# Another order of score groups, exponentials, transposes and expert tiles inside the attention steps

**Profile.** The page is one execution under the profiler, slowest core; times in us unless marked ns, Lnnn a source line. Parts: engine busy times, 40 slices in busy tenths (PEclk is TensorE's granted clock), DMA queues, the critical chain, the costliest instruction groups (busy, mean ns, idle before and its releaser), DMA issues.

```text
span 939.0 us, 20705 instructions
## 1 busy us (share of the span) xinstructions
PE 768.2 (82%) x7024; PEld 532.7 (57%) x7024; DVE 710.7 (76%) x2067; ACT 757.8 (81%) x1068; POOL 471.5 (50%) x629
## 2 busy tenths in 40 slices
PE   2665699878978779998899999989999899885753
PEld 2522356656655556676666666666677676662321
DVE  6698978868558476776878789684858879779596
ACT  3296868768979678897899999989989989687890
POOL 1037843358888863443557667654444535334220
PEclk9577789889989889999999999999999999897795
DMA  6991143435565555555576757756566758650121
GB/s 169 353 302 39 44 121 102 116 95 164 158 165 168 157 153 161 152 148 139 155 211 186 214 153 227 209 163 186 162 207 200 226 171 238 184 182 9 49 87 45
DMA packets 110520, 149.51 MB, mean 159 GB/s; under 512 B 15744, under 2 KB 60928, under 8 KB 110416
## 3 DMA queue, kind: packets, MB, share of 16 engines
q1 hardware_dynamic: 101552, 129.95, 48.8%
q0 software_dynamic: 8864, 18.24, 5.5%
HBM read 115.68 MB, written 37.19 MB: 163 GB/s over the span
## 4 chain that ended last, share of the span: by engine, by line
PE 32%; DVE 24%; ACT 16%; POOL 14%; issue 9%; DMA 4%; SPq 1%; DVEq 0%
POOL rows_in L599 7%; PE ps_hid L848 7%; ACT probs L626 6%; PE ps_misc L836 6%; PE ps_y L715 6%; ACT probs L634 5%; ACT hT L660 4%; POOL probs L576 4%; PE ps_score L700 3%; POOL rows_out L607 2%; PE ps_misc L723 2%; PE ps_misc L775 2%; PE ps_misc L830 2%; DVE xn_half L1219 1%; DMA rows_out<-o_row,xs 1%
## 5 line engine op out<-in xcount | busy, mean ns | idle before, releaser
L626 ACT ACTIVATE probs<-ps_score 128x1024 f32<-128x1024 f32 x320 | 326.0, 1057 | 58.9 <-PE ps_score L700 58.6
L576 POOL TENSOR_SCALAR_AFFINE_SELECT probs<-probs 128x512 f32<-128x512 f32 (+1 forms) x320 | 182.6, 595 | 252.8 <-ACT probs L634 252.2
L634 ACT ACTIVATE probs<-probs 128x2048 f32<-128x2048 f32 (+1 forms) x128 | 302.8, 2366 | 1.5
L660 ACT ACTIVATE hT<-ps_hid,w_t 128x128 f32<-128x128 f32 x596 | 173.8, 400 | 78.8 <-PE ps_hid L848 77.2
L607 POOL DMA_INDIRECT rows_out<-o_row,xs x149 | 150.4, 1009 | 135.9 <-DVE o_row L1175 107.7
L715 PE MATMUL ps_y<-probs,v_aug 128*32 128x512 f32 (+3 forms) x2048 | 179.3, 471 | 24.9 <-POOL probs L576 24.7
L848 PE MATMUL ps_hid<-xsT,w_t 128*128 128x128 f32 x1192 | 166.9, 285 | 9.1 <-ACT hT L660 6.2
L836 PE MATMUL ps_misc<-w_t,hT 128*128 128x128 f32 x1192 | 166.2, 285 | 2.6 <-DVE o_row L1171 2.6
L836 PEld LDWEIGHTS ps_misc<-w_t,hT 128*128 128x128 f32 x1192 | 159.0, 206 | 3.6 <-DVE o_row L1171 3.1
L848 PEld LDWEIGHTS ps_hid<-xsT,w_t 128*128 128x128 f32 x1192 | 153.1, 201 | 11.9 <-issue 8.7
L700 PE MATMUL ps_score<-qT,kT 64*128 64x512 bf16 (+3 forms) x1024 | 120.6, 318 | 46.7 <-ACT probs L626 41.3
(11 more groups left out here) (125 smaller groups left out, 863.8 us busy)
## 6 DMA issues: line engine op xcount, KB each, us to landing
w_t<-w_b SPq DMA_DIRECT2D x149, 320.0 KB, 3.5
w_t<-w_b SPq DMA_DIRECT2D x149, 258.0 KB, 3.1
rows_in<-w_t SPq DMA_DIRECT2D x38, 258.0 KB, 4.3
xs<-rows_in SPq DMA_DIRECT2D x149, 64.5 KB, 3.1
space<-rows_out SPq DMA_DIRECT2D x16, 512.0 KB, 4.8
x_res<-in_x SPq DMA_DIRECT2D x16, 256.0 KB, 3.8
out<-xn_half SPq DMA_DIRECT2D x16, 256.0 KB, 2.8
rows_out<-o_row,xs POOLq DMA_INDIRECT x149
```

The costliest lines, as they stand in the source:

```text
L576: nc.gpsimd.affine_select(out=part, in_=part, compare_op=ALU.is_ge, fill=0.0, base=0, pattern=[[0, n] for n in part.shape[1:-1]] + [[1, P] ...
L626: nc.scalar.activation(probs[g % 2][:, k * SLOT:(k + 1) * SLOT], ps_score[(SLOTS * g + k) % 2][:, :], ACT.Tanh, scale=1.0 / (CAP * HD ** 0 ...
L634: nc.scalar.activation(v, v, ACT.Exp, scale=CAP).then_inc(exp_done, 1)
L660: last = nc.scalar.activation(hT[m % T_RING][:, c * P:(c + 1) * P], ps_hid[:, c * P:(c + 1) * P], ACT.Relu, bias=w1_t[m % W_RING][:, F + c ...
```

**Starting point.**

| what | kernel before |
|---|---|
| median of three runs | 940.13 us |
| profiled execution, its own time | 940.71 us |
| its span in the profile | 939.0 us |
| TensorE (PE), matmuls busy | 768.2 us, 82% |
| ScalarE (ACT) busy | 757.8 us, 81% |
| VectorE (DVE) busy | 710.7 us, 76% |
| GpSimd (POOL) busy | 471.5 us, 50% |
| mean granted TensorE clock | 0.911 of full |
| tanh L626 / exp L634 / ReLU L660, busy | 326.0 / 302.8 / 173.8 us |
| chain that ended last, by engine | PE 32%, DVE 24%, ACT 16%, POOL 14%, issue 9%, DMA 4% |

**Reference program.**

```python
xn = layernorm(x)                                   # x: (16, 512, 128)

# attention: 16 heads of 8, 4 key/value heads
q, k = rope(rms_norm(xn @ w_q)), rope(rms_norm(xn @ w_k))
v = xn @ w_v
scores = tanh(q @ k.T / sqrt(8) / 50) * 50          # causal mask follows
attn = (softmax(scores) @ v) @ w_o

# feed-forward: 8 experts (128 -> 512 -> 128), two of them per token
logits = xn @ Wr.T + br
top_v, top_i = top_k(logits, 2);  w = softmax(top_v)
ffn = layernorm(xn + sum_j w_j * (relu(xn @ W1[i_j].T + b1) @ W2[i_j].T + b2)) * gamma + beta

out = x + attn + ffn
```

**Modification.**

`SLOT_STEPS` lets the second part's tiles run over steps 22 to 44 instead of 22 to 45, and the third part's over 45 to 57 instead of 46 to 57. Inside each of the four steps the parts stand in another order; no part is added or taken away, and all shapes, buffers and loads remain.

```diff
--- before.py
+++ after.py
@@ -49,7 +49,7 @@
 NEWTON = 11
 
 
-SLOT_STEPS = (7, 22, 46, 58)
+SLOT_STEPS = (7, 22, 45, 58)
 SCATTER_STEPS = [(2, 6), (11, 21), (29, 42)]
 COMBINE_AT = {29 + 2 * c: c for c in range(4)} | {47 + 3 * k // 2: 4 + k for k in range(8)} | {60 + k: 12 + k for k in range(4)}
 EARLY_MOVES = {0: [("zero", 1)], 2: [("tables",)], 4: [("zero", 2)]}
@@ -102,18 +102,18 @@
     def s(k):
         return ("scores", b, g, k)
 
-    return ((("normalise_x", b + 1), s(0), s(1), "slot", s(2), "slot", ("exp", b, 0, 0),
-             ("x_transpose", b + 1), s(3), ("pv", b - 1, 3, 0), "slot", s(4), ("pv", b - 1, 3, 1), "slot", ("exp", b, 0, 1),
-             ("qkv", b + 1, 0), ("qkv", b + 1, 1), "slot"),
-            (("qk_rms", b + 1, 0), s(0), s(1), "slot", ("y_transpose", b - 1, 1), ("qk_rms", b + 1, 1), s(2), "slot",
-             ("qk_rms", b + 1, 2), ("exp", b, 1, 0), s(3), ("qk_rms", b + 1, 3), "slot", ("pv", b, 0, 0), s(4), "slot",
-             ("exp", b, 1, 1), ("qk_rms", b + 1, 4), ("pv", b, 0, 1)),
-            (("split", b + 1, 0), s(0), s(1), "slot", ("y_tok", b - 1), s(2), ("split", b + 1, 1), "slot", ("exp", b, 2, 0),
-             s(3), ("split", b + 1, 2), "slot", ("pv", b, 1, 0), s(4), "slot", ("split", b + 1, 3),
-             ("exp", b, 2, 1), ("out_proj", b - 1), ("pv", b, 1, 1), "slot"),
-            (s(0), s(1), "slot", ("k_transpose", b + 1), s(2), "slot", ("exp", b, 3, 0),
-             ("q_transpose", b + 1, 0), s(3), ("y_transpose", b, 0), ("q_transpose", b + 1, 1), "slot", ("pv", b, 2, 0),
-             ("q_transpose", b + 1, 2), s(4), "slot", ("q_transpose", b + 1, 3), ("exp", b, 3, 1), ("pv", b, 2, 1)))[g]
+    return ((("normalise_x", b + 1), s(0), s(1), "slot", s(2), "slot", ("exp", b, 0, 0), ("x_transpose", b + 1),
+             ("pv", b - 1, 3, 0), s(3), "slot", s(4), ("pv", b - 1, 3, 1), "slot", ("exp", b, 0, 1), ("qkv", b + 1, 0),
+             "slot", ("qkv", b + 1, 1),),
+            (("qk_rms", b + 1, 0), s(0), ("y_transpose", b - 1, 1), s(1), ("qk_rms", b + 1, 1), "slot", s(2),
+             ("qk_rms", b + 1, 2), s(3), "slot", "slot", ("qk_rms", b + 1, 3), ("exp", b, 1, 0), ("pv", b, 0, 0), s(4),
+             "slot", ("exp", b, 1, 1), ("pv", b, 0, 1), ("qk_rms", b + 1, 4),),
+            (("split", b + 1, 0), s(0), s(1), "slot", ("y_tok", b - 1), s(2), ("split", b + 1, 1), "slot",
+             ("split", b + 1, 2), ("exp", b, 2, 0), s(3), "slot", ("pv", b, 1, 0), "slot", ("split", b + 1, 3), s(4),
+             ("exp", b, 2, 1), ("out_proj", b - 1), ("pv", b, 1, 1), "slot",),
+            (s(0), s(1), "slot", ("k_transpose", b + 1), ("exp", b, 3, 0), ("q_transpose", b + 1, 0), s(2), "slot", s(3),
+             ("y_transpose", b, 0), ("pv", b, 2, 0), ("q_transpose", b + 1, 1), "slot", ("q_transpose", b + 1, 2), s(4),
+             ("exp", b, 3, 1), ("q_transpose", b + 1, 3), ("pv", b, 2, 1), "slot",))[g]
 
 
 def make_order():
```

**Effect.** The kernel now needs 1.6% less time.

The changed kernel took 928.73 us, the median of five runs (924.08 to 930.86), beside 942.9 us for the kernel before in its five runs (939.57 to 947.33): ratio 0.9836, 95% interval 0.9807 to 0.9866, so about 15 us faster.

What follows compares the result with a forecast made beforehand. With ScalarE and TensorE nearly full in the middle, only ScalarE's idle time could be won. 940.1 us less 3.5 for the second part's sooner end and 5 for the new orders gave about 932 us, range 922 to 943 us.

Steps and rivals of the forecast that it cites:

- ScalarE and TensorE are both full in the middle, and only ScalarE's idle time can be won: From 350 to 700 us: ScalarE busy 315.81, TensorE 324.42 of 350 us; only ScalarE's idle time, there and around, is winnable.
- The fourth step gains since the long exponentials cover a tile's products: Fourth step: first exponential before group 2, last tile behind the second, so ReLUs find products done; part of 5 us.
- the 0.3 us: Attention steps: expected saving out of 1.8 us idle a step, in half to all steps, 5 us in sum.
- The sooner end of the second part saves 3.5 us: Step 47: without the wait for stores the weight load goes out 3 to 4 us sooner; 3.5 us off the end.
- The rival: Fourth step: TensorE's next tile waits, 0.7 us in each of 16 steps, ending at 947 us; slower by over 1%: 0.15.
- The first and third steps hardly change, the second gains: First three steps' orders: second does tanh of groups 2 and 3 and a ReLU before its first exponential; part of 5 us.
- The end behind 850 us stays: Kernel's end, behind 850 us: claimed to stay as it was, no saving counted.

**Why the prediction was right in direction and short in size.**

**The main cause.** The gain comes from the fourth attention step, the one that also transposes the next sequence's queries. With this step's new order alone the kernel took 927.16 us beside 945.57 us, 0.9819 of its time before (0.977 to 0.9868), as much as the whole change with 0.9836 (0.9807 to 0.9866); the whole change with only this step put back took 0.9951 (0.9921 to 0.998). ScalarE in one such step of the kernel before (start us, us, what, idle time before it and what ended it):

```profile
634.99 1.95 ACT L626 ACTIVATE probs<-ps_score 128x1024 f32<-128x1024 f32 x2
636.79 1.18 ACT L660 ACTIVATE hT<-ps_hid,w_t 128x128 f32<-128x128 f32 x4
637.79 1.09 ACT L626 ACTIVATE probs<-ps_score 128x1024 f32<-128x1024 f32 x1
638.70 1.99 ACT L634 ACTIVATE probs<-probs 128x2048 f32<-128x2048 f32 x1
640.50 1.10 ACT L626 ACTIVATE probs<-ps_score 128x1024 f32<-128x1024 f32 x1
641.69 1.14 ACT L660 ACTIVATE hT<-ps_hid,w_t 128x128 f32<-128x128 f32 x4
643.57 1.02 ACT L626 ACTIVATE probs<-ps_score 128x1024 f32<-128x1024 f32 x1 [0.74 <-PE ps_score L700]
645.61 1.14 ACT L660 ACTIVATE hT<-ps_hid,w_t 128x128 f32<-128x128 f32 x4 [1.02 <-PE ps_hid L848]
646.62 2.78 ACT L634 ACTIVATE probs<-probs 128x3072 f32<-128x3072 f32 x1
649.28 1.04 ACT L626 ACTIVATE probs<-ps_score 128x1024 f32<-128x1024 f32 x1
```

And the same step of the changed kernel:

```profile
626.08 1.95 ACT L626 ACTIVATE probs<-ps_score 128x1024 f32<-128x1024 f32 x2
627.89 1.18 ACT L660 ACTIVATE hT<-ps_hid,w_t 128x128 f32<-128x128 f32 x4
628.89 1.98 ACT L634 ACTIVATE probs<-probs 128x2048 f32<-128x2048 f32 x1
630.69 2.00 ACT L626 ACTIVATE probs<-ps_score 128x1024 f32<-128x1024 f32 x2
632.99 1.14 ACT L660 ACTIVATE hT<-ps_hid,w_t 128x128 f32<-128x128 f32 x4 [0.30 <-PE ps_hid L848]
634.00 1.04 ACT L626 ACTIVATE probs<-ps_score 128x1024 f32<-128x1024 f32 x1
635.08 2.76 ACT L634 ACTIVATE probs<-probs 128x3072 f32<-128x3072 f32 x1
637.79 1.14 ACT L660 ACTIVATE hT<-ps_hid,w_t 128x128 f32<-128x128 f32 x4
638.81 1.96 ACT L626 ACTIVATE probs<-ps_score 128x1024 f32<-128x1024 f32 x2
```

From first tanh to next first tanh it is 649.28 - 634.99 = 14.29 us before and 638.81 - 626.08 = 12.73 us after. In the old order the last tile's ReLU stands ahead of the second exponential. All five score groups had their tanh by 644.59, so this exponential of 2.78 us could have run; but it stands behind the ReLU, and ScalarE sat idle 1.02 us. The new order puts it in that gap and does the ReLU at 637.79 with no wait.

The 0.74 us before the fifth tanh was a wait for its scores. TensorE in the same two steps, from the second tile's first product (L848) to the scores of the fifth group (L700), in the kernel before and in the changed kernel:

```profile
640.60 1.06 PE L848 MATMUL ps_hid<-xsT,w_t 128*128 128x128 f32 x8
641.58 1.07 PE L715 MATMUL ps_y<-probs,v_aug 128*32 128x512 f32 x8
642.58 0.62 PE L775 MATMUL ps_misc<-ident_b,q_rows 128*128 128x128 bf16 x8
643.13 0.39 PE L700 MATMUL ps_score<-qT,kT 64*128 64x128 bf16 x4
...
631.90 1.06 PE L848 MATMUL ps_hid<-xsT,w_t 128*128 128x128 f32 x8
632.79 0.61 PE L775 MATMUL ps_misc<-ident_b,q_rows 128*128 128x128 bf16 x8
633.33 0.39 PE L700 MATMUL ps_score<-qT,kT 64*128 64x128 bf16 x4
```

In the old order a product with the values (L715) stands between them, and the scores begin 2.53 us behind the tile's product; in the new order that product comes before the tile, and they begin 1.43 us behind it. The wait is gone, and the second tile's ReLU waits 0.30 us instead. The last tile's move alone brought 0.66 us in this step, the rest of the new order alone 0.76 us; for the whole kernel they brought 0.9951 (0.993 to 0.9972) and 0.9922 (0.9892 to 0.9952). How much of the rest is owed to the earlier first exponential and how much to the earlier product with the values is not shown.

So the exponential that stood ready waited 1.02 us behind the blocked ReLU. The Trainium skill, page "PSUM — Partial Sum Buffer", section "Engine vs sequencer instructions", states that the queues of ScalarE, VectorE and GpSimd are strict FIFO. This case's trace agrees, with the 1.02 us.

Point by point:

- *ScalarE and TensorE are both full in the middle, and only ScalarE's idle time can be won: held.* ScalarE's busy time stayed (757.8 and 758.1 us), and its wait for the experts' first product between 150 and 850 us fell from 77.2 to 62.3 us. Over attention steps 8 to 57 it had 14.1 us less idle time, and these steps took 13.4 us less.
- *The fourth step gains since the long exponentials cover a tile's products: held in mechanism, too small in size.* The new orders were put at 5 us, as some 0.3 us out of a mean idle time of 1.8 us a step. The fourth step alone was worth 1.57 us in each clean turn (one without a longer wait), 17 us in the run with it alone (945.57 times 0.0181). So the mis-sized term is the 0.3 us, for which no row was given, and with it the even spread over the steps: of the 94.4 us that ScalarE was idle in steps 8 to 57, the twelve fourth steps held 44.8 us and the twelve third steps 6.2 us. A clean fourth step had 1.76 us, no more than the mean, but lost 1.57 us of them, nearly all and not a sixth. The sum was loose too: 0.3 us in half to all of the 52 steps that were counted would be 8 to 16 us and not 5. Reading one fourth step's timeline would have shown both waits with the operations that could fill them.
- *The sooner end of the second part saves 3.5 us: wrong.* With it alone the kernel took 1.0028 of its time (0.9997 to 1.0058). In step 47 of the kernel before the queue did wait for the last stores before the picked rows, but the loads run ahead of use, and the ReLU behind the late weights lost little:

```profile
699.42 1.14 ACT L660 ACTIVATE hT<-ps_hid,w_t 128x128 f32<-128x128 f32 x4 [1.44 <-PE ps_hid L848]
```

It waited 1.44 us, where such a ReLU in other fourth steps waited 1.02. So the late load cost some 0.4 us; the 3 to 4 us by which it went out late is not what the end paid. Step 47 did become shorter with the sooner end alone, 14.30 us instead of 16.68, but it then has three tiles instead of four, and steps 44 and 48 have four instead of three and took 14.53 us each instead of 12.26 and 12.25. So in its trace what was won in one place was paid in another, and step 33, also with a fourth tile, took 17.68 us, 5 us more.
- *The rival, that the last ReLU behind the second exponential holds up TensorE's next tile for 0.7 us: did not happen.* Moving the last tile there alone was faster, 0.9951 (0.993 to 0.9972). In its trace the clean first steps behind such a step (32, 44 and 48) took 12.37 us instead of 12.26, so about 0.1 us was lost and not 0.7; and twelve of the sixteen fourth steps carry tiles.
- *The first and third steps hardly change, the second gains: not borne out by the traces, cause open.* With all four new orders and the second part ending as before, steps 8 to 57 of one execution show the first steps 12.1 us shorter in sum than in the kernel before, the second 11.5 us longer and the third 5.3 us longer; with the fourth step's order alone it was 3.8 us shorter, 0.2 us longer and 3.3 us longer. No run moved these steps one by one. With the old fourth step, all three new orders and the sooner end gave 0.9951, the sooner end alone 1.0028, so there they bring something. Beside the new fourth step they are within the spread (0.9791 with all orders, 0.9819 with the fourth alone).
- *The end behind 850 us stays: held.* From the first tanh of step 58 to the end it was 89.4 us before and 88.2 us after.

A gain of 8 us was forecast and one of 15 us measured, so over 1% faster, to which 0.42 was given, with 0.43 for within 1%. That 932 us still lies near 928.73 is partly luck. The two errors have opposite signs: 3.5 us claimed that were not there, and some 12 us of the fourth step left out. And the forecast started from 940.13 us, while the kernel before had a median of 942.9 us in the five runs that it was compared with.

**What to carry to other kernels.**

Where two engines are both over 90% busy, look for idle time by the place in the repeating step, not as a mean: a gap that returns at the same place in each turn may be set by the order, as here, and a long operation of that engine that stands ready behind the gap can fill it. Put the long operation ahead of the short one that waits for another engine, and check each move against the timeline of one clean step. In this kernel a queue's wait for a store cost only what was left after the loads that ran ahead were used up, 0.4 us in the case above: take it from the consumer's idle time, not from the time at which the load went out.

**What the runs showed of the hardware that was not expected.**

A fourth tile costs very different times. In step 48 of the changed kernel (a first step, four tiles for three) it took 14.41 us instead of 12.25, so 2.16 us; in step 33 18.19 us instead of 12.62, so 5.57 us. The chain of waits of the changed kernel in step 33:

```profile
491.80 0.97 POOL rows_in L599
...
493.08 6.37 DMA rows_out<-o_row,xs
...
500.62 2.67 DMA w_t<-w_b
...
503.34 1.45 PE ps_hid L848 x8
```

Step 33 lies in the stretch in which GpSimd also scatters the third part's rows. A store issued behind a scatter took 6.37 us to land, where the one ahead of the picked rows in step 47 took 3.52 us in the kernel before; SyncE's queue waits for such a store before it reuses a row buffer, and the next weights come after it. That the scatter is what made the store long was not tried. The long store is not new either: in step 33 of the kernel before, with three tiles, such a store took 5.55 us, and TensorE waited 0.41 us for the weights. With the fourth tile and the old orders it waited 2.80 us.

The late weights cost twice. With the sooner end alone TensorE's granted clock in step 33 was 1.00 of full before that wait of 2.80 us and 0.57 from 517 to 521 us behind it (1.00 again from 521 us on), so mostly the lower of its two levels (1.2 instead of 2.4 GHz): the tile's first product took 1.98 us where it otherwise took 1.06, and the product with the values that follows 2.29 us instead of 1.50.

A repeated gap did not mean too few buffers. The Trainium skill, page "Perfetto Trace Analysis", section "Optimization Strategy", says that the same gap repeating on the engine that should be full can mean that SBUF or PSUM is short for the next tile. Here that was not the reason: ScalarE's gaps of 1.02 and 0.74 us in the fourth steps went with the same buffers, by order alone, and 0.30 us was left.
